# Moving work on three engines and one DMA queue at the seam between two phases of a two-layer kernel

## The edit

The edits lie at the seam of the phases and leave the arithmetic as it is. (1) In the last step of phase one ACT and DVE make the first output chunks (`oo(0)`) before they turn to the unit, and the last unit's pieces are spread over the step, each at a later place; PE's four `oo` are each made one place earlier, the first before the wait for the split qkv product. (2) The splits of `ag` and `bl` move from that step into step 0 of phase two, behind the split of the next pair; PE's wait for them moves to its first `gate`. (3) The last two stores of `x1` are issued by SP, not by ACT. (4) In steps 0 and 1 of phase two the four output-layer units are split behind the step's fourth `y_set`, two to a step, not one behind the second `y_set` and one behind the third. (5) SP loads units 2 and 3 right behind the second group's loads, before the loads of the third and fourth. (6) POOL loads the first group only when the last qkv product of phase one is done.

```diff
# SP: behind body(IA - 1, last=True)
+            last_g = group_cols(GA - 1).rearrange("p (b n) -> p b n", b=4)
+            for h in range(2):
+                sp.wait_ge(s_res, FA - 4 + 4 * h)
+                n = slice(h * BT // 2, (h + 1) * BT // 2)
+                sp.dma_start(x1[NB - 4:NB, :, n].rearrange("b p n -> p b n"), last_g[:, :, n]).then_inc(s_last, 16)
...
             load_slots(0, 1, seconds)
+
+            for q in range(2, 4):
+                sp.wait_ge(s_wul, NPC * (UNITS_A + q - 1))
+                load_unit(IA, q)
...
-                    if first and u == 1:
-                        for q in range(2, 4):
-                            sp.wait_ge(s_wul, NPC * (UNITS_A + q - 1))
-                            load_unit(IA, q)
# POOL, first_slots
+                pool.wait_ge(s_z, NP)
                 pool.wait_ge(s_st[0], 16 * (IA - 1))
# ACT, a_step (DVE's a_step has the same edits with unit_lo, chunk_lo, residual)
-                unit_hi(i, q, (0, 1))
+                end = last and q == 3
+                if end:
+                    oo(0)
+                else:
+                    unit_hi(i, q, (0, 1))
                 wait(act, s_qk, i, 4, q + 1)
...
-                unit_hi(i, q, (2,))
-                oo(0)
+                unit_hi(i, q, (0,) if end else (2,))
+                oo(1 if end else 0)
...
-                oo(1)
+                oo(2 if end else 1)
...
-                oo(2)
+                if end:
+                    unit_hi(i, q, (1,))
+                oo(3 if end else 2)
...
-                if not (last and q == 3):
+                if end:
+                    unit_hi(i, q, (2,))
+                else:
                     z_hi(i, q + 1)
-                else:
-                    chunk_hi(K + 4)
-                    chunk_hi(K + 5)
-                oo(3)
+                    oo(3)
# ACT, behind phase one
-            def store_half(h):
...
-            out_chunks(IA - 1, 1, range(6))
-            store_half(0)
-            out_chunks(IA - 1, 1, range(6, K))
-            store_half(1)
+            out_chunks(IA - 1, 1, range(K))
# ACT, b_step (DVE's likewise)
                 y_set(i, q, 1)
-                if first and q < 2:
-                    unit_hi(IA, 2 * q, range(NPC), 2 * q)
                 if not (last and q == 3):
                     x_hi(i, q + 1, phase_b=True)
+                if first and q == 0:
+                    chunk_hi(K + 4)
+                    chunk_hi(K + 5)
                 y_set(i, q, 2)
+                y_set(i, q, 3)
                 if first and q < 2:
-                    unit_hi(IA, 2 * q + 1, range(NPC), 2 * q + 1)
-                y_set(i, q, 3)
+                    for n in range(2 * q, 2 * q + 2):
+                        unit_hi(IA, n, range(NPC), n)
# PE, a_step
                 zz(0, 1)
+                if not more:
+                    oo(0)
...
-                oo(0)
+                oo(0 if more else 1)
...
-                oo(1)
+                oo(1 if more else 2)
...
-                oo(2)
+                oo(2 if more else 3)
...
-                oo(3)
+                if more:
+                    oo(3)
# PE: the wait for ag and bl
+                if isinstance(i, int) and i == 0 and q == 0:
+                    pe.wait_ge(s_wl, NCH)
...
-            pe.wait_ge(s_wl, NCH)
```

More of the change, by code:

```diff
@@ L702, in a_step @@
                 e.then_inc(s_qkh, 1)
-                if not (last and q == 3):
+                if not end:
                     mix_hi(i, q + 1)
-                unit_hi(i, q, (2,))
-                oo(0)
+                unit_hi(i, q, (0,) if end else (2,))
+                oo(1 if end else 0)
                 wait(act, s_sm, i, 4, q + 1)
@@ L792, in b_step @@
                     gate_exp(pi, pu)
-                if first and q < 2:
-                    if q == 0:
-                        for n in range(2):
-                            act.wait_ge(s_us[n], 16 + 16 * UNITS_A // 2)
+                if first and q == 0:
+                    for n in range(2):
+                        act.wait_ge(s_us[n], 16 + 16 * UNITS_A // 2)
                 y_set(i, q, 1)
-                if first and q < 2:
-                    unit_hi(IA, 2 * q, range(NPC), 2 * q)
                 if not (last and q == 3):
                     x_hi(i, q + 1, phase_b=True)
+                if first and q == 0:
+                    chunk_hi(K + 4)
+                    chunk_hi(K + 5)
                 y_set(i, q, 2)
+                y_set(i, q, 3)
                 if first and q < 2:
-                    unit_hi(IA, 2 * q + 1, range(NPC), 2 * q + 1)
-                y_set(i, q, 3)
+                    for n in range(2 * q, 2 * q + 2):
+                        unit_hi(IA, n, range(NPC), n)
                 if j == 0 and before:
@@ L944, in oo @@
                         chunk_lo(K + 2 * q + n // 2)
-                unit_lo(i, q, (0, 1))
+                end = last and q == 3
+                if end:
+                    oo(0)
+                else:
+                    unit_lo(i, q, (0, 1))
                 wait(dve, s_qkh, i, 4, q + 1)
@@ L952, in a_step @@
                 e.then_inc(s_qkl, 1)
-                if not (last and q == 3):
+                if end:
+                    unit_lo(i, q, (0,))
+                else:
                     mix_lo(i, q + 1)
-                oo(0)
+                oo(1 if end else 0)
                 wait(dve, s_s, i, 4, q + 1)
@@ L965, in a_step @@
                 v.tensor_scalar(pn[:, :], ex[:, :], soft[:, 2:3], SP, ALU.mult, ALU.mult).then_inc(s_p, 1)
-                unit_lo(i, q, (2,))
+                if not end:
+                    unit_lo(i, q, (2,))
                 if not (last and q >= 2):
                     x_lo(i, q + 2, 0)
-                oo(1)
+                oo(2 if end else 1)
                 wait(dve, s_pth, i, 4, q + 1)
@@ L973, in a_step @@
                     x_lo(i, q + 2, 1)
-                oo(2)
+                if end:
+                    unit_lo(i, q, (1,))
+                oo(3 if end else 2)
                 wait(dve, s_uh, i, 4, q + 1)
@@ L977, in a_step @@
                                        op0=ALU.mult, op1=ALU.subtract).then_inc(s_ul, 1)
-                if not (last and q == 3):
+                if end:
+                    unit_lo(i, q, (2,))
+                else:
                     z_lo(i, q + 1)
-                else:
-                    chunk_lo(K + 4)
-                    chunk_lo(K + 5)
-                oo(3)
+                    oo(3)
                 wait(dve, s_oh, i, 4, q + 1)
@@ L1086, in b_step @@
                 y_set(i, q, 1)
-                if first and q < 2:
-                    unit_lo(IA, 2 * q, range(NPC), 2 * q)
                 if j == 0 and before:
@@ L1093, in b_step @@
                         x_lo(i, q + 1, b, phase_b=True)
+                if first and q == 0:
+                    chunk_lo(K + 4)
+                    chunk_lo(K + 5)
                 y_set(i, q, 2)
+                y_set(i, q, 3)
                 if first and q < 2:
-                    unit_lo(IA, 2 * q + 1, range(NPC), 2 * q + 1)
-                y_set(i, q, 3)
+                    for n in range(2 * q, 2 * q + 2):
+                        unit_lo(IA, n, range(NPC), n)
                 if before:
```

5 lines of the change are left out of this document (removed).

## The computation

```python
y  = einsum('bct,bcd->bdt', x, cond_w[ids])           # per batch: 64 x 64 channel mix
q, k, v = split(y @ Wqkv + bqkv)                      # 1024 -> 3 x 256
a  = softmax(q @ k.T / 16) @ v
x  = x + a @ Wo + bo                                  # layer one
z  = einsum('bsi,boi->bso', x, weight[ids])           # per batch: a 1024 x 1024 matrix of its condition
lora = the one of four ranks (8, 16, 32, 64) that a softmax gate picks per token, times its normalized weight
x  = x + z @ W.T + b + lora                           # layer two
```

## The kernel as it stood

| | us |
|---|---|
| median of 3 runs | 2296.03 (2295.94 to 2296.12) |
| profiled execution, its time | 2296.87 |
| its span, first to last instruction | 2295.2 |
| PE busy in the span | 2251.0 (98%) |
| DVE / ACT busy | 1238.0 / 953.9 |

### One profiled run, no edit

One profiled execution on the slowest core, in us unless ns is written; L12 is line 12 of the kernel. 1 busy time (PEld: TensorE's weight loads), 2 busy tenths in 40 slices (PEclk: granted clock), 3 DMA queues, 4 the chain that ended last, 5 costly groups with the idle time before them and its releaser, 6 DMA issues.

```text
span 2295.2 us, 73807 instructions
## 1 busy us (share of the span) xinstructions
PE 2251.0 (98%) x28506; PEld 1753.5 (76%) x28506; DVE 1238.0 (54%) x3438; ACT 953.9 (42%) x2461; POOL 61.6 (3%) x128
## 2 busy tenths in 40 slices
PE   7999999999999879999999999999999999999998
PEld 4777777777777578887878787878787878787876
DVE  7777777777777753444344434443444344434443
ACT  5776777667776642222222222222222222222221
POOL 4000000000000000000000000000000000000000
PEclk9999999999999999999999999999999999999999
DMA  7668777677677742131123132113215132331303
GB/s 286 250 256 303 266 275 286 259 279 278 247 278 261 282 162 112 39 130 57 53 97 130 57 128 95 57 57 129 94 57 201 41 111 72 115 112 39 130 20 111
DMA packets 108960, 356.46 MB, mean 155 GB/s; under 512 B 27600, under 2 KB 28752, under 8 KB 79184
## 3 DMA queue, kind: packets, MB, share of 16 engines
q1 hardware_dynamic: 97584, 279.84, 33.7%
q0 software_dynamic: 10112, 72.36, 8.5%
q10 hardware_dynamic: 1056, 1.05, 0.1%
HBM read 218.99 MB, written 134.22 MB: 154 GB/s over the span
## 4 chain that ended last, share of the span: by engine, by line
PE 95%; DMA 2%; DVE 1%; issue 1%; SPq 0%; ACT 0%; POOL 0%; DVEq 0%; ACTq 0%; POOLq 0%
PE bank L1168 21%; PE bank L1299 19%; PE bank L1270 19%; PE bank L1272 10%; PE bank L1301 10%; PE bank L1125 4%; PE bank L1126 4%; PE bank L1127 4%; PE bank L1281 1%; PE bank L1308 1%; PE bank L1309 1%; DMA stage<-w_in 1%; PE bank L1283 1%; DMA x<-xr 1%; DVE wf L874 0%
## 5 line engine op out<-in xcount | busy, mean ns | idle before, releaser
L1270 PE MATMUL bank<-xs,w 128*128 128x128 f16 x8192 | 627.9, 220 | 9.4 <-DVE xs L881 9.4
L1168 PE MATMUL bank<-w,xs 128*128 128x384 f16 x3072 | 552.9, 327 | 4.4 <-DVE w L894 4.4
L1270 PEld LDWEIGHTS bank<-xs,w 128*128 128x128 f16 x8192 | 480.9, 98 | 11.3 <-issue 9.9
L1299 PE MATMUL bank<-y,wf 128*128 128x512 f16 x2048 | 483.8, 379 | 0.8 <-DVE xr L924 0.8
L763 ACT ACTIVATE zh<-bank 128x256 f32<-128x256 f32 x256 | 97.7, 382 | 779.7 <-PE bank L1272 776.9
L1168 PEld LDWEIGHTS bank<-w,xs 128*128 128x128 f16 x3072 | 290.5, 98 | 164.8 <-DVE w L894 2.6
L1272 PE MATMUL bank<-xs,w 128*128 128x64 f16 x8192 | 407.3, 193 | 0.0
L920 DVE SCALAR_TENSOR_TENSOR xr<-bank,xr 128x256 f32 (+1 forms) x256 | 108.8, 425 | 432.5 <-PE bank L1309 387.5
L1299 PEld LDWEIGHTS bank<-y,wf 128*128 128x128 f16 x2048 | 197.0, 98 | 186.5 <-DVE xr L924 1.1
L1272 PEld LDWEIGHTS bank<-xs,w 128*128 128x128 f16 x8192 | 337.3, 98 | 0.0
L1301 PE MATMUL bank<-y,wf 128*128 128x256 f16 x2048 | 265.3, 273 | 0.0
(11 more groups left out here) (158 smaller groups left out, 2087.1 us busy)
## 6 DMA issues: line engine op xcount, KB each, us to landing
stage<-w_in SPq DMA_DIRECT2D x68, 1024.0 KB, 8.9
w<-ws POOLq DMA_DIRECT2D x68, 1024.0 KB, 6.6
ws<-wf SPq DMA_DIRECT2D x64, 1024.0 KB, 6.9
out<-xr SPq DMA_DIRECT2D x128, 256.0 KB, 2.3
xr<-x_in SPq DMA_DIRECT2D x31, 1024.0 KB, 8.0
x<-xr SPq DMA_DIRECT2D x31, 1024.0 KB, 4.4
xr<-x SPq DMA_DIRECT2D x124, 256.0 KB, 3.5
wcf<-wc_in SPq DMA_DIRECT2D x128, 32.0 KB, 4.5
```

Source lines behind the costliest of these rows:

```text
L1168: e = mm(zps[q % 2][h][:, 0:384], lhs, rhs[:, k, h * 384:(h + 1) * 384], start=(k == 0 and lhs is a and rhs is wq_h), stop=(k == K - 1 and ...
L1270: mm(both, hi[:, k, c], x_k, start=(k == 0), stop=False)
L1299: mm(fps[m % 2][:, :], wf_h[:, k, c], yhl[:, u, k, :], start=(k == 0), stop=False)
```

## On the chip

New time over old: 0.995, so faster.

The changed kernel took **2285.66 us**, the median of 6 runs from 2283.59 to 2286.94; before took 2296.13 beside it (6 runs, 2295.94 to 2298.25). The ratio is 0.995, its interval 0.994 to 0.9961: 10.5 us are gone, where 11 were forecast and 2285.0 was the number.

What follows compares the result with a forecast made beforehand. PE, 95% of the chain, was the bound; only its waits and half clock were winnable. 12.8 - 1.0 - 1.0 = 10.8, say 11, gave span 2284.2, profiled 2285.9, median 2285.0; forecast 2281.5 to 2288.5 (0.62), whole range 2280 to 2291.

Steps and rivals of the forecast that it cites:

- wait before set 3: Step 0 of phase two: PE waits 1.4 us for quarter 3 of the weights, with ends of 0 and 3.
- loss to the clock: Step 2 of phase two: half clock after the 3.7 us gap at the transposes costs 1.0 us (0 to 2.8).
- The last step: Last step of phase one: ol ends 3.1 us earlier; of 1.5 won at qkl, 0.3 stays at sm.
- its 22: Seam of the phases: some 22 us (1%) is the most that the change can win.
- the prediction's lower bound of 2.0: Last step of phase one: the two splits alone, with nothing else won, bring ol 2.0 us earlier.
- The stores: Start of phase two: with no stores on ACT, its half split is done by about 797; PE's gap is about 1.9 us.
- its 4.8: Start of phase two: PE starts at 800.8 instead of 805.64, 4.8 us earlier.
- Units behind conversions, and loaded early: Steps 0 and 1 of phase two: the wait of 4.89 goes; units 2 and 3 end at 833.3.
- Where the stall went: Step 2 of phase two: transposes come at 840.7, 12.8 us earlier, after a new wait of 3.7.
- The backlog rival: Phase two's second group: queued stores and loads delay its pairs, 1 to 3 us on DVE's chain, 2286 to 2288; chance 0.10.
- The path: Seam to ffn_lora: transposes 12.8 us earlier, less 1.0 us lost waiting for the copy of the transposed result.
- The step from the profiled time to the median: Whole kernel: the median of runs lies 0.84 us under the profiled time, 2285.9 to 2285.0.

Runs made afterwards that it cites:

- e0: The changed kernel unaltered, measured again as the yardstick for the other runs: 2285.1 us, ratio 0.995.
- e3: The changed kernel with the splits of ag and bl back in the last step of phase one: 2286.82 us.
- e5: The changed kernel with the last two stores of x1 issued by ACT again: 2288.92 us.
- e12: The changed kernel with the last two x1 stores on ACT again and PE's gaps filled by unused products: 2285.1 us.
- e1: The changed kernel with the four output-layer units split behind the second and third y_set again: 2291.47 us.
- e2: The changed kernel with SP loading units 2 and 3 behind the twelve pair loads again: 2292.96 us.
- e7: The changed kernel with ffn_main of two output chunks ahead of the transposes in step 2 of phase two: 2282.93 us.
- e6: The changed kernel with POOL no longer held until the last qkv product: 2285.44 us.
- e9: The changed kernel with SP loading output-layer units 0 and 1 behind the last two x1 stores: 2288.7 us.
- e10: The changed kernel with units 0 and 1 loaded behind the x1 stores and only once the third weight quarter has landed: 2285.96 us.

## Looking back

### Why the prediction was right, step by step

Counted from the start of zl, so that the 0.66 us of phase one stays out (us; the rows are those of the profiled execution):

| step | predicted | measured |
|---|---|---|
| qkl starts | 3.2 | 3.13 |
| sm starts | 6.2 | 5.97 |
| ol starts | 11.7 | 11.66 |
| last residual ends | 18.7 | 18.59 |
| PE starts phase two | 20.1 | 19.93 |
| wait before set 3 | 1.4 | 1.80 |
| step 2 of phase two starts (wait) | 44.7 (0.7) | 44.93 (0.17) |
| transposes (wait) | 60.0 (3.7) | 59.44 (2.75) |
| wait for mT | 1.0 | 0.60 |
| loss to the clock | 1.0 | 0 here, 1.6 in e0's profile |

- **The last step.** ol is 3.1 earlier, as forecast, and of the 1.5 won at qkl 0.6 stays at sm, where 0.3 was forecast. e3 shows that this stretch is on the path: putting two splits back moved ol by 1.35 us and the median by 1.7.
- **Falls that it didn't read.** The prediction counts one fall of the clock in before. The profile has two more, in the last step and behind the gap of 4.89:

```profile
787.40:790.90 3.50, 3.35 (x18) 2.20 (x16) 2.19 (x8) 2.36 (x7) 0.00 (x0) 0.51 1.03 434
...
838.60:842.10 3.50, 2.74 (x35) 2.77 (x36) 2.50 (x5) 2.62 (x5) 0.00 (x0) 0.51 0.00 0
```

With PE busy for 3.35 and 2.74 us in them, about 3 us more could be won, by estimate, than its 22. And the 3.1 holds for an execution without a fall in the last step: before starts ol 14.80 us after zl, e0, with a fall there as in before, 12.83. That is 1.97, the prediction's lower bound of 2.0; the other 1.17 is the clock, which its sum did not have there.
- **The stores.** PE's gap at the start of phase two is 1.87 us, forecast at about 1.9, without the fall. e5 shows what the move is worth: 3.8 by the medians; by the profiles 1.2 of later start and 2.2 of clock (e12). The prediction had the later start in its 4.8, and the clock in the sets of step 0, which it timed at full clock.
- **Units behind conversions, and loaded early.** e1 and e2 show each as needed: 6.4 and 7.9 us without them. The two are not independent (either way the transposes wait for the units), so they don't add up.
- **Where the stall went.** Where the prediction put it: before the transposes, released by mhl. It is 2.75, not 3.7. The units ended as forecast (827.77 + 4.77 = 832.54, 52.5 us after zl; the forecast 833.3 was 52.6 after the zl of before); the chain behind them took 6.97 to the transposes, where 7.4 was worked out from estimates of y_set and gating; and PE came to its transposes 0.4 later than forecast. e7 shows that it still costs.
- **The backlog rival** fell. Measured, the stores landed by 812.7 and the pairs were in time. What the Trainium skill says of ring order (the section that the prediction names) agrees with the landings, 14.0 us against 9.4 without the units ahead, but nobody waited for them. What the backlog did hold up was POOL's quarter, the wait before set 3 that the sum had at 1.4.
- **The mis-sized terms, and luck.** The path: 12.8 - 1.0 = 11.8 forecast, 13.32 - 0.60 = 12.7 measured, 0.9 too little. The clock: 1.0 forecast, and only at the transposes; none in the profiled execution, 1.6 in e0's, where the last step has its part. The step from the profiled time to the median: 0.84 was taken off, as before had it, and 2.07 had to be added. So for the profiled execution the prediction said 2285.9 where 2283.59 was measured, 2.3 too high, and its step to the median was 2.9 too low. That 2285.0 stands within 0.7 of 2285.66 is luck; the size of the gain, its places and the wait that is left are not.

### What to carry to other kernels

A small evacuation that PE waits for should not stand behind a big split that has half a step of slack, and loads that unlock a late step should not queue behind a batch of loads for a later one: each of the two orders cost 6 to 8 us by the medians when put back alone, the clock's falls in it. When gaps shrink, look at what is left of the clock's fall: a shorter gap may lose it in some executions and not in others, so one profiled execution can't price it; take the term from several runs, or fill the gap and see. Count profiles from a point in front of the edit (here zl): what differs before it is not the edit's, and here it came to as much as the smaller effects. Products that PE can do in any order (here ffn_main) fill a wait without added work: moving them into it gave 2.2 us by the medians, 1.6 by the profiles.

### What the runs showed of the hardware

- The same gaps let the granted clock fall in one execution and not in another: 0.8, 1.0 and 2.8 us in e0 (0.51 at 786.1 and at 840.7) and in the profiled changed kernel (1.00 throughout). The fall at 786.1 came with no gap over 1.1 us before it in that step; gaps of 3.70 to 3.90 were followed by a fall in the profiles of before, e1 and e5.
- A wait of 2.28 us near 47 us, the same in all, was followed by a fall in the profiles of e1, e5, e6 and e7 and in no other; it moved the whole rest of the program by 1.7 us.
- A load of 1.05 MB from POOL's queue took 10.0 to 11.4 us while the DMA engines were full, with a share near 1 (before, the changed kernel, e9), and 6.1 when SP moved 0.59 MB beside it (e10). In e9 it had 20.8% of the engines beside 81.5%.
